# A fused attention and Fourier layer: VectorE's order in a step, the evictions ahead of the running sum

## What was changed

In the loop over the steps, VectorE's `add(s)`, which waits for both exponentials of step s, moves from ahead of the evictions of the fillers that end in step s to behind them. Everything else stands as it was.

```diff
             for s in range(15, NSTEP):
-                add(s)
                 for j in plan.done[s]:
                     if jobs[j][0] == "V" and jobs[j][2] == 0:
                         v.wait_ge(s_wv, (jobs[j][1] + 1) * 48)
                     consume(j)
+                add(s)
                 for c in plan.chores[s]:
                     chore(c)
                 if s in plan.z_at:
```

## The computation

```python
# x: (8, 4096, 1024); 16 heads of 64
xn = _layernorm(x)
def attn(xn):
    q, k, v = (xn @ Wq.T + bq), (xn @ Wk.T + bk), (xn @ Wv.T + bv)   # split into heads
    scores = jnp.einsum('bhqd,bhkd->bhqk', q, k) * scale             # scale = 1/8
    attn = jax.nn.softmax(scores, axis=-1)
    out = jnp.einsum('bhqk,bhkd->bhqd', attn, v)                     # heads joined again
    return out @ Wo.T + bo
def ffn(xn):
    x_freq = jnp.fft.fft(xn, axis=-1)
    y_freq = jnp.einsum('bnd,do->bno', x_freq, w)                    # w complex
    return jnp.real(jnp.fft.ifft(y_freq, axis=-1)) + bias
return x + attn(xn) + ffn(xn)
```

## Where the time went without the edit

| | before |
|---|---|
| time, median of 3 runs | 2118.59 us (2117.82 to 2118.98) |
| profiled execution, its time | 2118.6 us |
| its span, slowest core (cores 2110.3 to 2117.0) | 2117.0 us |
| PE busy | 2017.5 us, 95% |
| ACT busy | 1988.2 us, 94% |
| DVE busy | 1685.2 us, 80% |
| L610 ACT, exponentials, x2048 | 1929.7 us |
| L755 DVE, running sum, x896 | 1096.8 us, mean 1224 ns |
| L678 DVE, evictions of F, O1, O2, x192 | 130.5 us, mean 685 ns |
| chain that ended last, by engine | PE 86%, issue 4%, DVE 4%, ACT 4%, DMA 2% |

### One profiled run, no edit

The page is one execution under the profiler, slowest core; times in us unless marked ns, Lnnn a source line. Parts: engine busy times, 40 slices in busy tenths (PEclk is TensorE's granted clock), DMA queues, the critical chain, the costliest instruction groups (busy, mean ns, idle before and its releaser), DMA issues.

```text
span 2117.0 us, 39837 instructions; the slowest of 8 cores (2110.3 to 2117.0 us)
## 1 busy us (share of the span) xinstructions
PE 2017.5 (95%) x12096; PEld 623.8 (29%) x12096; DVE 1685.2 (80%) x1890; ACT 1988.2 (94%) x2137; POOL 34.0 (2%) x67
## 2 busy tenths in 40 slices
PE   5889989999999999999999999999999999999896
PEld 3532222233332222333222222223332222222221
DVE  5969989997777777777777787777778777888886
ACT  5979989999999999999999999999999999998894
POOL 0000001000000000000000000000000000000000
PEclk9999999999999999999999999999999999999998
DMA  8433013200012111001121111210002222346466
GB/s 223 130 75 51 1 21 51 53 1 1 1 14 60 61 51 51 1 1 34 46 55 61 51 42 59 61 50 21 6 1 46 66 90 90 109 156 185 145 206 197
DMA packets 70572, 138.99 MB, mean 66 GB/s; under 512 B 8288, under 2 KB 9312, under 8 KB 70240
## 3 DMA queue, kind: packets, MB, share of 16 engines
q1 hardware_dynamic: 60048, 119.04, 17.9%
q0 software_dynamic: 9744, 17.31, 5.3%
q10 hardware_dynamic: 576, 0.09, 0.0%
HBM read 103.38 MB, written 50.33 MB: 73 GB/s over the span
## 4 chain that ended last, share of the span: by engine, by line
PE 86%; issue 4%; DVE 4%; ACT 4%; DMA 2%; DVEq 0%; ACTq 0%; SPq 0%; POOL 0%; POOLq 0%
PE pS L489 28%; PE pO L506 24%; PE pF L439 6%; PE pF L416 6%; PE pF L423 6%; PE pF L430 6%; PE pF L471 5%; ACT pbuf L610 3%; PE pF L451 1%; DMA slots<-x 1%; DVE psum_p L755 1%; PE pF L518 1%; PE pF L443 1%; DVE xh L678 1%; PE pF L521 1%
## 5 line engine op out<-in xcount | busy, mean ns | idle before, releaser
L610 ACT ACTIVATE pbuf<-pS 128x1024 f16<-128x1024 f32 x2048 | 1929.7, 1027 | 75.5 <-PE pS L491 70.3
L755 DVE TENSOR_TENSOR psum_p<-psum_p,pbuf 128x2048 f16<-128x2048 f16 x896 | 1096.8, 1224 | 247.4 <-ACT pbuf L610 222.1
L489 PE MATMUL pS<-qbuf,kbuf 64*128 64x512 f16 x1920 | 742.6, 387 | 14.8 <-ACT pbuf L610 14.7
L491 PE MATMUL pS<-qbuf,kbuf 64*128 64x512 f16 x1920 | 743.5, 387 | 0.0
L506 PE MATMUL pO<-pbuf,slots 128*64 128x512 f16 x2048 | 635.2, 392 | 5.5 <-ACT pbuf L610 5.3
L508 PE MATMUL pO<-pbuf,slots 128*64 128x512 f16 x2048 | 635.6, 392 | 0.0
L489 PEld LDWEIGHTS pS<-qbuf,kbuf 64*128 64x128 f16 x1920 | 177.3, 92 | 769.9 <-issue 768.8
L506 PEld LDWEIGHTS pO<-pbuf,slots 128*64 128x64 f16 x2048 | 140.8, 108 | 237.5 <-issue 237.1
L491 PEld LDWEIGHTS pS<-qbuf,kbuf 64*128 64x128 f16 x1920 | 177.3, 92 | 0.0
L471 PE MATMUL pF<-xnt,slots 128*128 128x512 f16 x512 | 152.3, 389 | 23.1 <-DVE xh L678 15.1
L423 PE MATMUL pF<-xnt,wqb 128*128 128x512 f16 x512 | 150.3, 385 | 3.4 <-DVE rt L734 2.0
(11 more groups left out here) (65 smaller groups left out, 934.7 us busy)
## 6 DMA issues: line engine op xcount, KB each, us to landing
part_scr<-xh SPq DMA_DIRECT2D x128, 256.0 KB, 2.1
xh<-part_scr SPq DMA_DIRECT2D x128, 256.0 KB, 3.3
slots<-x SPq DMA_DIRECT2D x32, 512.0 KB, 4.6
xh<-x SPq DMA_DIRECT2D x64, 256.0 KB, 3.0
out<-xh SPq DMA_DIRECT2D x64, 256.0 KB, 3.7
wkb<-wk POOLq DMA_DIRECT2D x8, 256.0 KB, 6.1
wqb<-wq POOLq DMA_DIRECT2D x8, 256.0 KB, 7.1
wvb<-wv POOLq DMA_DIRECT2D x4, 512.0 KB, 5.8
```

The source lines that it names most:

```text
L489: te.matmul(b[:, 0:512], k[0:64, kc * 128:(kc + 1) * 128], q[0:64, :], start=True, stop=True)
L491: te.matmul(b[:, 512:1024], k[64:128, kc * 128:(kc + 1) * 128], q[64:128, :], start=True, stop=True, tile_position=(64, 0)).then_inc(s_sc, 1)
L610: sc.activation(pbuf(s)[:, (u % 2) * 1024:(u % 2 + 1) * 1024], ps[u % 2], AF.Exp, bias=-LN64, scale=0.125).then_inc(s_ex, 1)
L755: v.tensor_tensor(psb(g), psb(g), pbuf(s), ALU.add).then_inc(s_add, 1)
```

## Measured

The kernel now needs 1.1% less time.

With the new order the kernel takes 0.9887 of the time before (95% interval 0.9871 to 0.9904): 24 us less, about 2094.7 us. The forecast was 2106 us.

The account below looks back on a forecast made before the run. TensorE and ScalarE bound the middle, with slack only at both ends. Half of TensorE's 26.6 us of eviction waits (15.1, 6.0, 5.5) goes: 2118.6 - 13 = 2105.6 us; predicted 2106 us, between 2095 and 2119.

Parts of the forecast that it names:

- The direction: Whole kernel: faster by over 0.2% at chance 0.68, within 0.2% at 0.21, slower at 0.11.
- the middle would gain nothing: Between 500 and 1800 us TensorE and ScalarE run nearly without a gap, so an earlier eviction has nobody to hurry.
- an eviction ahead of the sum frees its bank earlier: In VectorE's step order: the bank is free up to 1.23 us earlier; the sum starts at most one eviction later.
- the gain lies in TensorE's waits for banks: On the path: TensorE waits 26.6 us for evictions of output rows, a query block and the Fourier matrix.
- I take half of it as gone: TensorE's waits for evictions, 26.6 us in all: half estimated to go, 13 us.
- The average and the bound: First wait for output rows: 0.66 us on average (15.1/23), less than the 1.23 us by which an eviction moves.
- A second step missed: VectorE, each step: filler mostly done when the second exponential ends, so the 0.68 us eviction uses the 0.61 us idle.
- The rival that the prediction named: Where VectorE is at 90%: late fillers hold back sums, exponentials, scores; 1.23 us at some seven places, about 2127 us; slower 0.11.

## Review

### Why the prediction was wrong

**The cause.** In the last seven groups the fillers are short output projections, and 40 steps end a filler whose PSUM bank the next step's fillers need. With the sum first, a full bank stood behind a sum of 1.22 us before VectorE emptied it (1.04 us in a step read from the trace); TensorE waited, and ScalarE with it. That stage took 238.95 us before and 217.74 after, 21.2 of the 24 us, or 0.53 us a step on average over the 40. With the new order in just those steps (and five like them earlier) the kernel took 2091.7 us; with the new order in the other 339 steps it took 2124.63. With the old order and half of each sum left out from group 56 on, it took 2101.5 us, so the length of the sum was most of the delay. About 1.3 of the 21.2 us came by TensorE's clock: the core that had 2.4 GHz in that stage both times went from 237.65 to 217.72 us.

**What was right.** The direction; that the middle would gain nothing (1375.00 us for 45 groups before, 1375.08 after); that an eviction ahead of the sum frees its bank earlier; and that the gain lies in TensorE's waits for banks.

**The step that failed: "I take half of it as gone", 13 us of 26.6.** The prediction added up TensorE's recorded waits for evictions (15.1 us for the output rows, 6.0 for a query block, 5.5 for the Fourier matrix) and let half of them go. That TensorE waits for banks was right; this term was mis-sized, 13 us where 24 went, in two ways, and the clock's part, about 2.5 us in all (an estimate from cores at an equal clock), was not in the sum.

The share was too small. The recorded waits fell from 26.6 to 7.8 us, so 18.8 went, not 13. The reason given for the half, that the normalisation and the Fourier sums hold up part of these waits and stay where they are, did not bear it out: the matmuls of the output rows (L471) wait for evictions of such rows 3.8 us before (15.1 - 11.3) and 3.8 after (5.2 - 1.4) outside the last seven groups, all of it behind the last step, where no sum stands, and of the other 22.8 us 18.8 went. The average and the bound were both in the prediction, 0.66 us a wait and 1.23 us to move, and they point to most of the waits going.

And a recorded wait is smaller than the time it costs. In a step read from the trace before, two matmuls that begin at 2023.41 us take 0.60 us together and one alone 0.38, so they begin 0.22 apart; the third could have begun at 2023.85 and began at 2024.35, 0.50 us late, while its row says 0.34, counted from the modelled end of the one before. TensorE's waits in the last seven groups after (core 0, 1856.3 to 2074 us):

```profile
PEld pF L471 <- issue: 30.4, 115, 1.0
...
PE pF L471 <- DVE xh L678: 1.4, 2, 0.7
PE pF L471 <- DVE qbuf L658: 0.8, 1, 0.8
```

Before, these three were 52.3, 11.3 and 6.0 us. Core 5, whose granted clock was 1.00 in that stage both times, has the same six figures, and on it the stage fell by 19.9 us, the matmuls' own waits by 15.1 and the idle time ahead of the weight loads by 21.9: the waits come out a quarter too small, the loads' row a tenth too large. Most of what the waits miss stands as busy time: for the same 1206 matmuls at the same clock the matmul row was busy for 216.24 us before and 212.49 after. The Trainium skill, "Perfetto Trace Analysis", section "Identifying the Most-Contended Engine", says that the busy share of matmuls is no good measure of how close a kernel is to the chip's peak, as they are pipelined, and to judge by the floating-point work done per time and the weight loads' busy share instead. This trace agrees on the matmuls, whose busy share rose by 7% (216.24 of 237.65 us, then 212.49 of 217.72) where the work per microsecond rose by 9%; the weight loads' share rose by 8% (58.41 us, then 57.66) and was hardly the better measure here.

**A second step missed and cost nothing.** The prediction had the filler mostly done by the time that the step's second exponential ends, so that the eviction would use the idle time in which VectorE waits for it. In the step that it read (a sum at 1024.57 us before), VectorE after the change waits 0.80 us for the filler, evicts, and begins the sum 0.97 us after the exponential instead of 0.17. VectorE's idle time moved more than it was used: ahead of sums from 247.4 to 108.0 us, ahead of evictions from 30.4 to 154.6. In the middle nobody waits for these sums, as the 1375.08 us show.

**The rival that the prediction named**, sums held back by an eviction that waits for a late filler, at about 2127 us, exists: with the new order in the 339 steps that have no hurry the kernel took 2124.63 us, and its trace has VectorE idle 1.02 us for a filler and then two sums in a row ahead of a needed eviction. That the two times are near is luck. The prediction let the late sums stop the exponentials for want of a buffer; in that run ScalarE waits for a sum once, 0.5 us on one of the eight cores, while TensorE's waits for evictions in the last seven groups rose from 17.3 to 20.0 us. In the whole change the needed evictions stand ahead of the sums, and what is left of this harm is small: 217.74 us for the last stage against 217.12 with only the needed ones moved.

### What to carry to other kernels

Order a helper engine's work in a step by who waits for the result: a PSUM bank that the next step takes goes ahead of a sum whose buffer has steps to spare. Move only what is waited for, since an early eviction that nobody needs can hold up the work behind it. To size such a gain from a profile, take the waits recorded at matmuls as a lower end (15.1 us for 19.9 here) and the idle time ahead of the weight loads that the waits add as an upper one (21.9), and compare cores at an equal clock.

### What the hardware showed that was not expected

A stage with hardly any bank wait repeats very closely: groups 12 to 56 took 1375.0 or 1375.1 us on every one of the eight cores, before, after and in all three experiments, with a granted clock of 1.00, while the last seven groups could be moved between 217.1 and 243.1 us (medians of the cores) by VectorE's order and the clock that went with it. There the granted clock followed TensorE's waits: it was 1.00 on all eight cores with the whole change and with only the 45 steps moved, and below 1.00 on seven cores before, on all eight with the other 339 steps moved and on four with the half sums. Before, the core at 1.000 took 237.65 us, the six at 0.993 took 238.90 to 239.13 and the one at 0.986 took 240.12.

And after an eviction ended at 2023.99 us the matmul that waited for it began at 2024.35, so the handing over of a bank took 0.36 us beyond the eviction itself. The same 0.36 us stand at the other 26 waits of these matmuls (L471) for an eviction on that core, but for one of 0.39.
